# First attention of a four-layer kernel: who splits the weights, and when context copies, value copies and expert rounding are done in a pair step

## Chip, cores and metric

One core of one Trainium2 chip runs the whole kernel in one launch. The metric is the device time of that launch in microseconds, the median of several runs. A profiled execution gives the trace; its times are counted from the start of its span.

## What is computed

The input x has 16 batches of 64 tokens of 128 channels. Four layers follow one another, each added to x with a tanh gate. Only the first and a part of the fourth matter here:

```python
x = x + tanh(g_xattn[0]) * attention0(layernorm(x), ctx, ctx)   # 16 heads of 64, causal
x = x + tanh(g_ffn[0])   * experts0(layernorm(x))               # 8 experts, 176 hidden, top 2
x = x + tanh(g_xattn[1]) * attention1(layernorm(x), ctx)
x = x + tanh(g_ffn[1])   * block(layernorm(x))                  # quantised weights, experts 8 x 448
# quantised weights: groups of 128 values,
# wq = (clip(round(w / scale) + base, 0, 15) - base) * scale
```

The expert weights of the fourth layer come in 12 chunks of 128x896 (seven groups per partition). Each chunk is rounded long before it is used, beside the work of earlier layers.

## The kernel before

Every engine has its own list of instructions, written out by hand; semaphores tie the lists together. An instruction that waits holds all that stands behind it in its list.

**The first attention** goes over eight pairs of heads, j = 0 to 7 (HP0 = 8). Each product in float32 is made of three in a reduced format, so a weight and an input are split in a high and a low part. Step j computes scores, softmax and outputs of pair j while the projections for pair j + 1 (and the values for two pairs, in even steps) are made. Kinds of step: FIRST (j = 0), ODD (1, 3, 5), EVEN (2, 4, 6), LAST (7). In ScalarE's list slot is 1 for FIRST and EVEN, in VectorE's it is 0 for them.

- **TensorE** (pair_step, L971): scores into banks 0 and 1 (L935, L942), after both key copies; outputs of pair j - 1 into banks 6 and 7 (values0, L965), after both copies of transposed probabilities; a wait for the low part of the weights (a_w_l); in FIRST and EVEN 24 value products into banks 2 to 5; query projections into banks 2 and 3 (L995, L998), where the values' copies must be out of the banks; key projections into banks 6 and 7 (L1002, L1005), where ScalarE's and VectorE's copies of the outputs (the context) must be out; then the transposes of the normalised probabilities (L952).
- **ScalarE** (pair_step, L606): w_h, the high part of the next weights (L612), copies of transposed probabilities (L553), in odd steps m_round (L588), two exponentials (L543) with the context copy output_in (L603) between them, value copies (L598), query and key copies (L565, L570), in odd steps m_floor (L593).
- **VectorE** (pair_step, L1646): w_lo, the low part of the weights (L1525), maxima and subtractions (L1553, L1555), the context copy (L1655), sums and reciprocals (L1561, L1563), value copies (L1644), the maxima of a chunk (L1606), the key copy keys_in (L1530); then in FIRST and EVEN the minima and m_scales of chunk j // 2, in ODD and LAST the ranges of the fourth layer's own weights (L1567, L1568) and m_whole (L1637), which ends a chunk and adds one to the semaphore m_clip.
- **GpSimd** (L354): in odd steps m_scale (L340) and m_base (L348), then two normalisations of probabilities (L334).

A chunk n goes through VectorE's m_ranges and m_scales, GpSimd's m_scale, ScalarE's m_round, GpSimd's m_base, ScalarE's m_floor and VectorE's m_whole. Chunks 0 to 7 share two buffers, so chunk n may be loaded when chunk n - 2 has ended.

**The SP queue** issues nearly all transfers. Its list for this stage:

```python
def columns(j, slot):            # weights w0[j + 2] into the buffer of slot
    sp.wait_ge(s["a_w_l"], j + 1)
    ...
def weights_chunk(n):            # chunk n of the expert weights
    sp.wait_ge(s["m_clip"], n - 1)
    ...
for j in range(HP0 - 2):
    columns(j, j % 2)
    if j % 2:
        weights_chunk(2 + j // 2)
weights_chunk(5)
```

columns(j) also waits until the key and query copies of the step that used the buffer are out (a_act, a_dve). ScalarE's w_h of step j reads w0[j + 1], and waits for its transfer.

**Behind the eight pairs** come the output projection with the layer's norm, quantisation of the fourth layer's own weights (quant_scales, L1570; clips, L1595), and GpSimd's low part of the context (L369). In the first expert layer (M0 = 11 hidden tiles) TensorE makes gate and up products, ScalarE the silu (L698), VectorE the product (hidden, L1733), GpSimd the gating (L391), TensorE the down product (L1123); chunks 4 and 5 are rounded between these. SP brings gate rows for tile m + 4 (gate_rows, L289) and chunks 6 and 7.

Of the kernel before, what the change touches and what calls it, by code (L numbers as in the profile page):

```python
# [50 lines left out]
def build(nc, cst_d, vec_d, x_d, ctx_d, ctx2_d, w0_d, wo0_d, bias_d, gu0_d, d0_d, wx_d, wl_d, wm_d, out_d):  # L51
    with ExitStack() as ctx:
# [189 lines left out]
        def _(sp):  # L242
# [34 lines left out]
            weights_chunk(5)  # L277

# [18 lines left out]
            for m in range(M0 - 4):  # L297

                sp.wait_ge(s["f_hid"], 2 * m + 2)
                gate_rows(m + 4)  # L300
                if m in (5, 6):
                    weights_chunk(m + 1)
# [14 lines left out]
        def _(pool):  # L317
# [34 lines left out]

            rstd(0)
            for j in range(HP0):  # L354
                if j % 2:
                    m_scale(j // 2)
                    m_base(j // 2)
                for c in range(2):
                    normalise(2 * j, c, 8, S)
# [22 lines left out]
            def expert_step(m, slot, count, first):  # L382
                for c in range(2):
                    pool.wait_ge(s["f_h1"], 2 * m + c + 1)
                    if first:
                        pool.wait_ge(s["row0"], c + 1)
                    elif c == 0:
                        pool.wait_ge(s[f"rows_in{slot}"], count)
                    if not first:
                        pool.wait_ge(s["f_down"], 2 * m + c - 1)  # L390
                    nc.gpsimd.tensor_tensor(hid[:, c, :], hid1[:, c, :], rows[:, slot, 512 * c:512 * c + 512],  # L391
                                            ALU.mult).then_inc(s["f_hid"], 1)
                    if (m, c) in ((2, 1), (7, 0)):
                        m_scale(4 + m // 7, 0, 4)
                    if (m, c) in ((3, 0), (7, 1)):
                        m_scale(4 + m // 7, 4, MT)
                    if (m, c) in ((4, 0), (8, 1)):
                        m_base(4 + m // 7, 0, 4)
                    if (m, c) in ((4, 1), (9, 0)):
                        m_base(4 + m // 7, 4, MT)  # L400
# [130 lines left out]
        def _(sc):  # L531
# [74 lines left out]
            def pair_step(j, kind, slot):  # L606
# [9 lines left out]
                if j % 2:  # L616
                    m_round(j // 2)
                exp_half(2 * j, 0, 0.125)
                if kind == ODD or kind == LAST:
                    output_in(j)  # L620
                exp_half(2 * j, 1, 0.125)
                if slot == 1:
                    values_in(n + 1, 2, v_sb[:, 0:2, :, :].rearrange("p t s d -> p (t s d)"))
                    values_in(n + 3, 4, v_sb[:, 4:6, :, :].rearrange("p t s d -> p (t s d)"))
                if kind == EVEN:
                    output_in(j)
                if kind != LAST:
                    q = n + (4 if slot == 1 else 0)
                    queries_in(q + 1, 0, slot)
                    queries_in(q + 2, 1, slot)  # L630
                    keys_in(q + 3, slot)
                if j % 2:
                    m_floor(j // 2)
# [78 lines left out]
            for m in range(2, M0):  # L712
                silu(m, 0)
                if m in (4, 8):
                    m_round(4 + m // 8)
# [5 lines left out]
                if m in (5, 9):  # L721
                    m_floor(4 + m // 8)
# [735 lines left out]
        def _(dve):  # L1458
# [187 lines left out]
            def pair_step(j, kind, slot):  # L1646
                first, last = kind == FIRST, kind == LAST
                n = proj_base(j, slot == 1)
                if not last:
                    w_lo(j + 2, 1 - slot, SPLIT[kind])  # L1650
                softmax_in(2 * j, 8, S)
                if not first:
# [3 lines left out]
                        "p a (i c) -> p a i c", c=P)).then_inc(s["a_out_dve"], 1)  # L1656
                softmax_sum(2 * j, 0, 8, S)
                softmax_sum(2 * j, 1, 8, S)
                if slot == 0:
                    values_in(n + 2, 3, v_sb[:, 2:4, :, :].rearrange("p t s d -> p (t s d)"))  # L1660
# [9 lines left out]
                if slot == 0:  # L1670
                    m_ranges(j // 2, "min")
                    m_scales(j // 2, 0, 8)
                else:
# [3 lines left out]
                    m_whole(j // 2)  # L1677
# [109 lines left out]
            for m in range(1, M0):  # L1787
                hidden(m, 0)
                if m in (1, 5):
# [447 lines left out]
```

## Time and profile before

| | |
|---|---|
| median of 3 runs | 438.62 us (437.41 to 439.1) |
| the profiled execution | 439.06 us |
| its span | 437.2 us |
| mean granted TensorE clock | 0.98 |
| first attention's pair steps | about 15 to 107 us of the span |
| first expert layer | about 133 to 183 us |

The span is what the trace covers; the rest of the execution's time lies around it. Busy time of an engine counts its instructions, not its waits, register and semaphore work. In a timeline, brackets behind a row hold the idle time of the engine just before it and the instruction that ended it.

### The profile page before, as it was taken

To read this page: it belongs to the slowest core of one execution; us is meant where nothing else is said; L and a number is where in the kernel's file an instruction comes from. 1 tells how busy PE (TensorE), PEld (TensorE's weight loads), DVE (VectorE), ACT (ScalarE), POOL (GpSimd) and SP (SyncE) were. 2 spreads that over 40 slices of the span, in tenths; PEclk is the share of its full clock that TensorE was granted. 3 is DMA by queue.
4 is the path that set the end of the run, shared out by engine and by line. 5 is a ranking of instruction groups with operands and counts; after the bars stand their busy time and mean duration, and the time that the engine had idled before them with its cause. 6 is when DMAs were issued, how large, how long until landed. Compare 5 with 4: busy or idle time off the path is not lost.

```text
span 437.2 us, 8848 instructions
## 1 busy us (share of the span) xinstructions
PE 387.7 (89%) x3490; PEld 321.7 (74%) x3490; DVE 332.9 (76%) x729; ACT 203.6 (47%) x352; POOL 196.2 (45%) x201
## 2 busy tenths in 40 slices
PE   8888787889898999897777689998899899999996
PEld 3567565679766888764656577997788788878985
DVE  5778898989964674679999799995676977845445
ACT  3546575657552443341521555335735554544521
POOL 2123334343515877632753496964126533840220
PEclk9998999999998999999999599999999999999999
DMA  8612020101316222100000000004000000000001
GB/s 293 242 26 69 26 68 26 45 2 43 138 62 237 101 105 86 35 9 1 0 1 1 0 1 0 3 1 169 0 2 1 1 0 1 1 0 1 2 0 49
DMA packets 6663, 20.24 MB, mean 46 GB/s; under 512 B 984, under 2 KB 1240, under 8 KB 6368
## 3 DMA queue, kind: packets, MB, share of 16 engines
q1 hardware_dynamic: 6624, 19.70, 12.9%
q8 instruction: 27, 0.44, 0.4%
q14 instruction: 12, 0.10, 0.1%
HBM read 19.13 MB, written 0.56 MB: 45 GB/s over the span
## 4 chain that ended last, share of the span: by engine, by line
PE 45%; DVE 33%; POOL 8%; issue 7%; ACT 5%; DVEq 0%; POOLq 0%; ACTq 0%
PE ps L1423 9%; PE ps L197 6%; PE ps L198 5%; PE ps L191 4%; PE ps L1123 4%; PE ps L193 4%; PE ps L192 4%; DVE den L1561 2%; DVE qB L1637 2%; PE ps L881 2%; POOL stg L340 2%; DVE prob L1555 2%; PE ps L1245 2%; DVE q_min L1568 1%; DVE mx L1553 1%
## 5 line engine op out<-in xcount | busy, mean ns | idle before, releaser
L1423 PEld LDWEIGHTS ps<-q1s,hid 128*128 128x128 f32 (+1 forms) x512 | 63.8, 190 | 9.1 <-issue 4.5
L1423 PE MATMUL ps<-q1s,hid 128*128 128x128 f32 (+1 forms) x512 | 66.4, 277 | 1.3 <-DVE hid L2055 1.3
L2068 DVE SCALAR_TENSOR_TENSOR hid<-ps,msc,act 128x512 f32<-128x512 f32 x56 | 41.9, 749 | 31.3 <-PE ps L1423 25.1
L858 ACT ACTIVATE act<-ps,msc 128x512 f32<-128x512 f32 x56 | 38.2, 687 | 53.9 <-PE ps L198 51.6
L197 PE MATMUL ps<-xh,w13T 128*128 128x512 f32 x112 | 49.2, 439 | 4.1 <-ACT act L858 1.3
L198 PE MATMUL ps<-xl,w13T 128*128 128x512 f32 x112 | 44.1, 394 | 0.0
L505 POOL TENSOR_TENSOR room<-room,hid 128x512 f32<-128x512 f32 x14 | 17.9, 1279 | 54.6 <-DVE hid L2055 54.5
L334 POOL TENSOR_TENSOR prob<-prob,rden 128x512 f32<-128x512 f32 x24 | 24.7, 1044 | 37.7 <-DVE rden L1563 37.7
L391 POOL TENSOR_TENSOR hid<-hid,room 128x512 f32<-128x512 f32 x22 | 29.8, 1358 | 21.8 <-DVE hid L1733 10.5
L543 ACT ACTIVATE prob<-prob 128x512 f32<-128x512 f32 x26 | 16.3, 626 | 39.8 <-DVE prob L1950 23.1
L1733 DVE TENSOR_TENSOR hid<-act,ps 128x512 f32<-128x512 f32 x22 | 15.1, 686 | 22.6 <-ACT act L698 17.5
L445 POOL TENSOR_TENSOR qbd<-q1s,q2s 128x512 f32<-128x512 f32 x16 | 22.3, 1400 | 13.6 <-DVE q1s L1934 8.7
L197 PEld LDWEIGHTS ps<-xh,w13T 128*128 128x128 f32 x112 | 21.1, 189 | 9.5 <-ACT act L858 3.3
L1123 PEld LDWEIGHTS ps<-room,hid 128*128 128x128 f32 x176 | 23.4, 196 | 5.8 <-issue 2.1
L1123 PE MATMUL ps<-room,hid 128*128 (+1 forms) x176 | 24.3, 283 | 2.8 <-POOL hid L391 2.7
L698 ACT ACTIVATE act<-ps 128x512 f32<-128x512 f32 x22 | 13.0, 595 | 27.8 <-PE ps L193 27.8
L340 POOL TENSOR_TENSOR stg<-stg,m_recip 128x896 f32<-128x896 f32 (+2 forms) x10 | 14.3, 1430 | 22.7 <-DVE m_base L1631 22.7
L191 PE MATMUL ps<-xh,w_h 128*128 128x512 f32 x38 | 17.8, 469 | 5.9 <-ACT v_sb L598 2.4
L198 PEld LDWEIGHTS ps<-xl,w13T 128*128 128x128 f32 x112 | 21.2, 190 | 2.4
L328 POOL TENSOR_TENSOR rs<-ve,half 128x4 f32<-128x4 f32 x10 | 11.1, 1111 | 23.5 <-DVE ve L1484 14.1
L881 PE MATMUL ps<-still 128*128 128x512 bf16 x72 | 19.7, 420 | 1.3 <-POOL still L318 1.3
L1595 DVE TENSOR_SCALAR st<-st,q_lo,q_hi 128x128 f32<-128x128 f32 x52 | 19.3, 428 | 0.2
(263 smaller groups left out, 1042.2 us busy)
## 6 DMA issues: line engine op xcount, KB each, us to landing
room<-gates_dram SPq DMA_DIRECT2D x10, 512.0 KB, 5.0
stg<-wm_dram SPq DMA_DIRECT2D x8, 448.0 KB, 3.6
wst<-w_dram SPq DMA_DIRECT2D x8, 257.0 KB, 3.8
st<-wm_dram SPq DMA_DIRECT2D x4, 448.0 KB, 5.2
st<-wl_dram SPq DMA_DIRECT2D x1, 1280.0 KB, 9.2
room<-gu_dram SPq DMA_DIRECT2D x1, 1152.0 KB, 5.5
cT<-ctx_dram SPq DMA_DIRECT2D x2, 512.0 KB, 6.1
room<-d_dram SPq DMA_DIRECT2D x1, 704.0 KB, 6.7
```

The source lines that it names most:

```text
L191: nc.tensor.matmul(out, a_h, b_h, start=start, stop=False, skip_group_check=True)
L197: nc.tensor.matmul(out, a, b_h, start=True, stop=False, skip_group_check=True)
L198: return nc.tensor.matmul(out, a, b_l, start=False, stop=True, skip_group_check=True)
L334: nc.gpsimd.tensor_tensor(pr, pr, per_group(rden[:, nb * c:nb * (c + 1)], nb, w), ALU.mult).then_inc(s["a_norm"], 1)
L340: ins = nc.gpsimd.tensor_tensor(home(n)[:, a:b], home(n)[:, a:b], per_group(qm["recip"][:, n % 2, a:b], b - a, P), ALU.mult)
L391: nc.gpsimd.tensor_tensor(hid[:, c, :], hid1[:, c, :], rows[:, slot, 512 * c:512 * c + 512], ALU.mult).then_inc(s["f_hid"], 1)
L445: nc.gpsimd.tensor_tensor(qbd[:, 8 * (n % 2):8 * (n % 2) + 8, i, :], q1s[:, b % 2, :].rearrange("p (b q) -> p b q", q=S), q2s[:, b % 2, :] ...
L858: nc.scalar.activation(act[:, c, :], bank(c), ACT.Silu, scale=msc[:, g:g + 1]).then_inc(s["m_act"], 1)
L881: T.matmul(bank(b), still[:, 0:P], still[:], start=True, stop=True, skip_group_check=True)
L1123: ins = T.matmul(ps[:, 6 + c, P * t:P * t + P], hid[:, c, P * t:P * t + P], d, start=(first and t == 0), stop=last, skip_group_check=True)
L1423: ins = T.matmul(ps[:, 6 + c, P * t:P * t + P], hid[r, c, P * t:P * t + P], w2T[r, m, :], start=(m == lo and t == 0), stop=(m == hi), skip ...
L2068: V.scalar_tensor_tensor(hid[:, c, :], bank(2 + c), msc[:, g:g + 1], act[:, c, :], ALU.mult, ALU.mult).then_inc(s["m_up"], 1)
```

## The change

On GpSimd w_lo is put at the head of steps 0 to 6, and VectorE's w_lo is gone from the pair steps. ScalarE copies the context ahead of the exponentials and does a value copy (EVEN, FIRST) or a query copy (ODD) between them; VectorE does its first value copy ahead of the sums. Rounding of chunk j // 2 is spread over two steps: ranges, scales and m_scale stay, while m_round, m_base, m_floor and m_whole move to the next even step. For chunk 3 there is none, so these move into the first expert layer, at m = 2 to 4, where m_scale of chunk 4 comes half a step later. SP issues chunk 5 behind the gate rows of m = 3. The loop over columns and chunks 2 to 4 on SP is as before.

```diff
--- before.py
+++ after.py
@@ -274,8 +274,6 @@
                 columns(j, j % 2)
                 if j % 2:
                     weights_chunk(2 + j // 2)
-            weights_chunk(5)
-
 
             sp.wait_ge(s["y_ready"], 2)
             sp.dma_start(gu_all[:, 0:2], gu0_d[:, 0:2]).then_inc(s["gu_first"], 16)
@@ -298,8 +296,8 @@
 
                 sp.wait_ge(s["f_hid"], 2 * m + 2)
                 gate_rows(m + 4)
-                if m in (5, 6):
-                    weights_chunk(m + 1)
+                if m in (3, 5, 6):
+                    weights_chunk(5 if m == 3 else m + 1)
 
             sp.wait_ge(s["q_stats"], 1)
             sp.dma_start(wscR[0:64, :], wsc[64:128, :]).then_inc(s["scr_in"], 16)
@@ -350,11 +348,20 @@
                 if b == MT:
                     ins.then_inc(s["m_based"], 1)
 
+            def w_lo(n, slot, cols):
+
+                pool.wait_ge(s["a_w_h"], n)
+                nc.gpsimd.tensor_tensor(w_l[:, cols], wst[:, slot, cols], w_h[:, cols].bitcast(F32),
+                                        ALU.subtract).then_inc(s["a_w_l"], 1)
+
             rstd(0)
             for j in range(HP0):
+                if j < HP0 - 1:
+                    w_lo(j + 2, (j + 1) % 2, SPLIT[FIRST if j == 0 else ODD if j % 2 else EVEN])
                 if j % 2:
                     m_scale(j // 2)
-                    m_base(j // 2)
+                elif j > 0:
+                    m_base(j // 2 - 1)
                 for c in range(2):
                     normalise(2 * j, c, 8, S)
 
@@ -390,9 +397,13 @@
                         pool.wait_ge(s["f_down"], 2 * m + c - 1)
                     nc.gpsimd.tensor_tensor(hid[:, c, :], hid1[:, c, :], rows[:, slot, 512 * c:512 * c + 512],
                                             ALU.mult).then_inc(s["f_hid"], 1)
-                    if (m, c) in ((2, 1), (7, 0)):
+                    if (m, c) == (2, 0):
+                        m_base(3, 0, 4)
+                    if (m, c) == (2, 1):
+                        m_base(3, 4, MT)
+                    if (m, c) in ((3, 0), (7, 0)):
                         m_scale(4 + m // 7, 0, 4)
-                    if (m, c) in ((3, 0), (7, 1)):
+                    if (m, c) in ((3, 1), (7, 1)):
                         m_scale(4 + m // 7, 4, MT)
                     if (m, c) in ((4, 0), (8, 1)):
                         m_base(4 + m // 7, 0, 4)
@@ -613,24 +624,26 @@
                                          ACT.Copy).then_inc(s["a_w_h"], 1)
                 if kind != FIRST:
                     attT_copies(j - 1)
-                if j % 2:
-                    m_round(j // 2)
+                if kind == EVEN:
+                    m_round(j // 2 - 1)
+                if kind != FIRST:
+                    output_in(j)
                 exp_half(2 * j, 0, 0.125)
-                if kind == ODD or kind == LAST:
-                    output_in(j)
+                if slot == 1:
+                    values_in(n + 1, 2, v_sb[:, 0:2, :, :].rearrange("p t s d -> p (t s d)"))
+                elif kind == ODD:
+                    queries_in(n + 1, 0, slot)
                 exp_half(2 * j, 1, 0.125)
                 if slot == 1:
-                    values_in(n + 1, 2, v_sb[:, 0:2, :, :].rearrange("p t s d -> p (t s d)"))
                     values_in(n + 3, 4, v_sb[:, 4:6, :, :].rearrange("p t s d -> p (t s d)"))
+                    queries_in(n + 5, 0, slot)
+                    queries_in(n + 6, 1, slot)
+                    keys_in(n + 7, slot)
+                elif kind == ODD:
+                    queries_in(n + 2, 1, slot)
+                    keys_in(n + 3, slot)
                 if kind == EVEN:
-                    output_in(j)
-                if kind != LAST:
-                    q = n + (4 if slot == 1 else 0)
-                    queries_in(q + 1, 0, slot)
-                    queries_in(q + 2, 1, slot)
-                    keys_in(q + 3, slot)
-                if j % 2:
-                    m_floor(j // 2)
+                    m_floor(j // 2 - 1)
 
             pair_step(0, FIRST, 1)
             for i in range(HP0 // 2 - 1):
@@ -711,15 +724,15 @@
             gate_up_hi(4)
             for m in range(2, M0):
                 silu(m, 0)
-                if m in (4, 8):
-                    m_round(4 + m // 8)
+                if m in (2, 4, 8):
+                    m_round(3 if m == 2 else 4 + m // 8)
                 if m == M0 - 1:
                     sc.wait_ge(s["wx_in"], 16)
                     sc.wait_ge(s["f_gu"], 2 * M0)
                     nc.scalar.activation(wx_h, wx_st[:], ACT.Copy).then_inc(s["hi_set"], 1)
                 silu(m, 1)
-                if m in (5, 9):
-                    m_floor(4 + m // 8)
+                if m in (3, 5, 9):
+                    m_floor(3 if m == 3 else 4 + m // 8)
                 if m + 3 < M0:
                     gate_up_hi(m + 3)
 
@@ -1646,18 +1659,17 @@
             def pair_step(j, kind, slot):
                 first, last = kind == FIRST, kind == LAST
                 n = proj_base(j, slot == 1)
-                if not last:
-                    w_lo(j + 2, 1 - slot, SPLIT[kind])
                 softmax_in(2 * j, 8, S)
                 if not first:
 
                     dve.wait_ge(s["a_out"], 2 * j)
                     V.tensor_copy(of_tiles(big[:, bass.ds(j - 1, 1), :], 1), ps[:, 7:8, :].rearrange(
                         "p a (i c) -> p a i c", c=P)).then_inc(s["a_out_dve"], 1)
+                if slot == 0:
+                    values_in(n + 2, 3, v_sb[:, 2:4, :, :].rearrange("p t s d -> p (t s d)"))
                 softmax_sum(2 * j, 0, 8, S)
                 softmax_sum(2 * j, 1, 8, S)
                 if slot == 0:
-                    values_in(n + 2, 3, v_sb[:, 2:4, :, :].rearrange("p t s d -> p (t s d)"))
                     values_in(n + 4, 5, v_sb[:, 6:8, :, :].rearrange("p t s d -> p (t s d)"))
                     m_ranges(j // 2, "max")
                 if not last:
@@ -1670,11 +1682,12 @@
                 if slot == 0:
                     m_ranges(j // 2, "min")
                     m_scales(j // 2, 0, 8)
+                    if not first:
+                        m_whole(j // 2 - 1)
                 else:
                     if j == 1:
                         dve.wait_ge(s["wl_in"], 16)
                     group_range(st, qs, 5 * (j // 2), 5 * (j // 2) + 5)
-                    m_whole(j // 2)
 
             pair_step(0, FIRST, 0)
             for i in range(HP0 // 2 - 1):
@@ -1786,6 +1799,8 @@
             gate_up_lo(3)
             for m in range(1, M0):
                 hidden(m, 0)
+                if m == 4:
+                    m_whole(3)
                 if m in (1, 5):
                     m_ranges(4 + m // 5, "max")
                 if m == 6:
```

## Rows read from the trace of the kernel before

**Rows 1.** The page's part 1: busy time, share of the span, instructions.

```profile
PE 387.7 (89%) x3490; PEld 321.7 (74%) x3490; DVE 332.9 (76%) x729; ACT 203.6 (47%) x352; POOL 196.2 (45%) x201
```

**Rows 2.** Busy time by pair step: PE, PEld, DVE, ACT, POOL; clock, DMA.

```profile
27.20:37.54 10.34, 8.25 (x151) 6.38 (x152) 8.34 (x20) 5.99 (x10) 5.47 (x4) 0.83 0.01 2
37.54:49.11 11.57, 9.97 (x177) 8.05 (x175) 10.54 (x18) 6.44 (x12) 2.05 (x2) 1.00 0.20 65
49.11:58.73 9.62, 7.09 (x150) 5.06 (x151) 8.89 (x21) 6.02 (x11) 5.49 (x4) 1.00 0.11 30
58.73:69.71 10.98, 9.90 (x177) 8.05 (x175) 9.97 (x17) 6.86 (x13) 2.05 (x2) 1.00 0.20 67
```

**Rows 3.** The chain that ended last, in order of time, 48 to 60 us.

```profile
48.25 0.75 DVE room L1530
...
53.37 1.04 ACT stg L588
```

**Rows 4.** Timeline of TensorE: start, duration, line, what; idle before, releaser.

```profile
20.74 0.50 PE L191 MATMUL ps<-xh,w_h 128*128 128x512 f32 x1 [0.93 <-ACT v_sb L598]
...
55.47 0.50 PE L191 MATMUL ps<-ch,w_h 128*128 128x512 f32 x1 [1.95 <-ACT room L603]
...
66.45 0.50 PE L191 MATMUL ps<-xh,w_h 128*128 128x512 f32 x1 [0.66 <-DVE v_sb L1644]
```

**Rows 5.** Timeline of the SP queue, 39 to 42 us.

```profile
39.78 0.33 SPq L269 DMA_DIRECT2D stg<-wm_dram  x1
40.21 0.37 SPq L263 DMA_DIRECT2D wst<-w_dram  x1
```

**Rows 6.** The page's part 6: transfers, size, median us to landing.

```profile
stg<-wm_dram SPq DMA_DIRECT2D x8, 448.0 KB, 3.6
wst<-w_dram SPq DMA_DIRECT2D x8, 257.0 KB, 3.8
```

**Rows 7.** Timelines of ScalarE and VectorE around step 3, and VectorE's in step 7.

```profile
48.31 0.42 ACT L612 ACTIVATE w_h<-wst 128x256 fp32r<-128x256 f32 x1
...
51.38 0.42 DVE L1525 TENSOR_TENSOR w_l<-wst,w_h 128x256 fp32r<-128x256 f32 x1
...
99.31 1.08 DVE L1637 SCALAR_TENSOR_TENSOR qB<-stg,m_base 128x896 bf16<-128x896 f32 x1
```

**Rows 8.** Groups by line and shape, 58.73 to 79.3 us: busy, mean ns.

```profile
L334 POOL TENSOR_TENSOR prob<-prob,rden 128x512 f32<-128x512 f32 x4 | 4.1, 1046 | 6.9 <-DVE rden L1563 6.9
...
L1561 DVE TENSOR_REDUCE den<-prob 128x8 f32<-128x512 f32 x4 | 2.7, 670 | 0.1
...
L543 ACT ACTIVATE prob<-prob 128x512 f32<-128x512 f32 x4 | 2.5, 624 | 3.0 <-DVE prob L1555 3.0
...
L965 PE MATMUL ps<-attT,v_sb 64*64 64x64 f32 x128 | 2.2, 218 | 0.0
L553 ACT ACTIVATE attT<-ps 128x512 f32<-128x512 f32 x4 | 2.2, 603 | 0.0
```

**Rows 9.** Timelines of VectorE and GpSimd where both are at work.

```profile
101.67 2.35 DVE L1685 COPY wsc<-q_scale 128x8 f32<-128x8 f32 x1
...
101.64 2.35 POOL L369 TENSOR_TENSOR cl<-cT,ch 128x1024 fp32r<-128x1024 f32 x1 [2.37 <-ACT ch L645]
...
181.13 2.16 DVE L1637 SCALAR_TENSOR_TENSOR qB<-stg,m_base 128x896 bf16<-128x896 f32 x1
```

**Rows 10.** Stretches of 1 us; behind the POOL count the granted clock.

```profile
34.00:35.00 1.00, 1.00 (x3) 0.75 (x3) 0.89 (x3) 1.00 (x3) 1.00 (x2) 0.50 0.00 0
...
37.00:38.00 1.00, 1.00 (x8) 0.62 (x6) 1.00 (x3) 1.00 (x3) 0.00 (x0) 0.99 0.00 0
```

**Rows 11.** Expert layer: a stretch by engine; chunk 6 on SP with its landing.

```profile
140.00:160.00 20.00, 20.00 (x125) 17.67 (x124) 13.54 (x23) 8.37 (x15) 14.49 (x13) 1.00 0.28 101
...
L269 SPq DMA_DIRECT2D stg<-wm_dram x1: 367/367/367, 160.7 to 160.7; - x1
...
DMA to landing us min/median/max: 8.8/8.8/8.8
```

## The prediction

> **What bounds the kernel now.** I read the page's first part for the whole span, then the first attention cut at its pair steps, then the chain of waits inside one odd step, then the SP queue. Over the span TensorE is busiest, VectorE next [rows 1]. The change lies in the first attention (span 15 to 107 us) and in the first expert layer behind it. Cut where TensorE starts each step's scores [rows 2], an odd step (j = 1, 3, 5) takes 10.34, then 9.62 us, an even one (j = 2, 4) 11.57, then 10.98 us (the steps j = 5 and 6 repeat the last two). No engine fills a step: in the odd one TensorE works 7.1 of 9.6 us. So waits set it. The chain through the odd step [rows 3] runs: VectorE's key copy at 48.25, minima and scales of an expert chunk, GpSimd's m_scale, ScalarE's m_round at 53.37, exponential and context copy; only then come the key projections (TensorE stood still for 1.95 us before 55.47 [rows 4]), key copy, ranges and m_whole. The step waits for the rounding of expert weights. In the even step value copies hold TensorE (0.66 us before 66.45) [rows 4].
>
> **The SP queue decides, I think.** Its list is unchanged here: columns(0), columns(1), chunk 2, columns(2), columns(3), chunk 3, columns(4), columns(5), chunk 4. chunk n waits until n - 1 m_wholes are done. Before, m_whole(0) ends step 1, chunk 2 is issued at 39.78, columns(2) right behind it at 40.21 [rows 5]; such a transfer lands 3.8 us later in the median [rows 6], at 44.0, and ScalarE's w_h of step 3 starts at 48.31, 4.3 us after that [rows 7]. The change moves m_whole(0) to the tail of step 2, behind minima and scales. columns(2) brings w0[4], which step 3's w_h reads at the start of that step; it is queued behind a chunk whose condition is now met only after step 3 has begun. The same holds for chunk 3, columns(4) and step 5. Step 1 (columns(0)), the even steps (columns(3) and (5) have a whole step to land) and step 7 (no w_h) are free of it. No circle arises: m_whole needs nothing from the late weights.
>
> **Part by part.** Durations without a group come from the groups by line [rows 8].
>
> First pair (j = 0): TensorE waited 0.93 us for a value copy behind both exponentials [rows 4]; between them it is free. The keys' end and with it the bias product come some 1.15 us earlier (0.93 and a hand-over). w_lo on GpSimd: the nearest row is its subtraction of 128x1024 in 2.35 us [rows 9], so 1.2 us for 512 columns and 0.6 us for 256, against 0.42 for 256 on VectorE [rows 7]. It runs while TensorE is at scores and outputs (2.5 us a step), so its cost is 0; without that cover it would be 0.2 to 0.5 us a step. ScalarE's copy ahead of it is where it was.
>
> Odd step, no late weights (j = 1): VectorE's softmax starts 0.4 us sooner without w_lo, the exponential follows the subtraction instead of m_round (1.2 us saved on ScalarE), and the context copy no longer waits. What is late next is VectorE's own context copy, behind both subtractions, and its two sums. Key copy ends 1.1 us earlier counted from the step's start: -1.1. In later odd steps m_whole (1.08 [rows 7]) stands ahead of the softmax, which takes back more than w_lo's 0.42 gives; unstalled they would take 10.05, +0.4 on 9.62.
>
> Even step: m_whole and w_lo no longer stand ahead of the softmax, and both value copies come before they are needed, so TensorE runs from values to keys without a hole: scores and outputs 2.55, 24 value products 3.0, 12 projections 2.9, key copy, 0.85 to the next scores, with m_max on VectorE 0.2 late: 9.7. That is -1.87 for j = 2, -1.3 for j = 4 and 6. m_round and m_floor of the previous chunk fill time in which ScalarE waits for the outputs: 0.
>
> Up to step 3 that is -1.15 - 1.1 - 1.87 = **-4.1 us**.
>
> Odd steps 3 and 5: let K be the start of VectorE's key copy that ends the even step; scores start at K + 0.86 [rows 2, 3]. Minima and scales take till K + 3.13 [rows 3, 7], m_whole 1.08: K + 4.2. SP issues the chunk 0.03 later, the columns 0.43 behind it [rows 5], landing 3.8 us later [rows 6]: w_h starts at K + 8.5. Behind w_h on ScalarE are queued the transposed probabilities, the context copy and both exponentials; behind w_lo on GpSimd m_scale and both normalisations; TensorE waits for outputs, then for the projections. From w_h on: w_h 0.42 [rows 7], two copies 1.1 (they overlap by 0.1), 64 output products 1.1, context copy 0.6, exponential 0.6, query copy 0.6 (both of 512 columns, as the copies), exponential 0.6, sum 0.7, reciprocal 0.2, normalisation 1.05, transposes 0.5: 7.5. The next scores start at K + 16.0, so the step takes 15.1 instead of 9.6: **+5.5 us each**, with 1.3 given back by the even step: 2 x 4.2 = +8.4. In it TensorE stands still about 7 us. The granted clock fell to 0.50 (the lower level, 1.2 GHz) after the idle before 33.58 and was back at full by 37 [rows 10], though it stayed up after the like idle before 55.47. At that level twelve projections cost some 1.6 us more, of which the chain through the normalisations covers 1.1: I put +0.5 each, **+1.0**; bounds 0 and 1.6 each.
>
> Here the Trainium skill gives another landing. DMA: Bandwidth & Descriptors, section on the anatomy of one DMA, fits 2.0 us plus bytes over 436 GB/s for transfers that GpSimd issues: 2.6 us for 257 KB, an estimate by which the sum would be 2.4 us lower. The trace has 3.8 for just these [rows 6], so it disagrees here, and the row decides.
>
> Last pair (j = 7): m_whole(2) delays the softmax by 1.0, m_round no longer delays the exponentials, m_whole(3) leaves the tail (1.08) [rows 7]. VectorE's scales then start 0.4 earlier, and wsc's copy, which took 2.35 us beside GpSimd's 2.35 us subtraction [rows 9], comes ahead of it; but the clips behind meet that subtraction, half a microsecond later than before. -0.7; bounds -2.3 (all of the hold gone) and +1.0 (m_whole(2) and m_scale(3) hold each other off).
>
> Expert layer: TensorE is busy 20.00 of 20 us there, VectorE 13.5, GpSimd 14.5, ScalarE 8.4 [rows 11]: it sets the pace, and the others have room. Added are m_base(3) in halves (about 1.8 on GpSimd), m_round, m_floor (1 each on ScalarE) and m_whole(3) (1.08); m_scale(4) comes half a step later: cost 0. On SP chunk 5 now stands behind gate_rows(7), ahead of gate_rows(8); it is issued after m_whole(3) at m = 4 and wanted by the maxima at m = 5. With the chunks' median landing of 3.6 us [rows 6] it is about in time. The upper bound is the landing of 8.8 us that chunk 6 had among row transfers [rows 11], some 5 us late, of which what TensorE has in hand covers 2: +3.
>
> Sum: -4.1 + 8.4 + 1.0 - 0.7 = +4.6 us. The profiled execution took 439.06, span 437.2 and 1.86 around it; that gives 443.7. The median of the runs is 438.62, 0.44 lower: **443.3**.
>
> **Rivals.** (a) *Faster.* The columns aren't late: what decides is whether columns(2) is issued before about K - 3.5. Then steps 3 and 5 take 10.05, their pairs give -0.9 each: -4.1 - 1.8 - 0.7 = -6.6, 432.0. For it speaks that every other edit shortens a wait; against it, m_whole would have to end 8 us before the place where the diff puts it. 0.08. (b) *Stalled, but paid for*: landing 1.2 us sooner each time, the full -2.3 in the last pair, no clock loss: 4.6 - 2.4 - 1.6 - 1.0 = -0.4, 438.2, and up to 440.8 with one of them missing. All must come together: 0.10. (c) *Slower than forecast*: the clock at its lower level costs 1.6 each (+2.2), or chunk 5 lands late in the expert layer (+3), or the early gains are half (+2). One and a half of these on 443.3: 447, 0.20. One rule counts here. VectorE instructions beside GpSimd were held: m_whole took 2.16 instead of 1.08 at 181.13 [rows 9]. GPSIMD Engine Reference of the Trainium skill, Key points, says the two contend where VectorE reads two SBUF inputs or runs in a two-port mode; by it w_lo on GpSimd hurts only beside such instructions, and the trace agrees. In the new order reductions and PSUM copies stand there, so (c) takes only the meeting of m_whole with m_scale from it. (d) the forecast: 0.62.
>
> **Numbers.** About 0.5% (2.2 us) is what a measurement can tell from no change: 436.4 to 440.8 is the same. Faster 0.08 (a), same 0.10 (b), slower 0.82 (c, d). Range 438.7 to 448.5: from (b) with little missing to (c) with one of its terms and half of another; it leaves out (a).
>
> **What would show it.** On SP, chunk 2 and columns(2) issued within 0.5 us behind the first m_whole, some 3 us after step 3's scores began; ScalarE idle for 7 us ahead of w_h in steps 3 and 5, released by the columns' transfer; odd steps near 10, 15 and 15 us, even ones near 9.7; m_whole(3) gone from the last pair. I am wrong if step 3's w_h waits for nothing, if even steps stay at 11, or if the expert layer shows idle on TensorE.

## The result and the profile after

The changed kernel took 447.33 us in the median (446.5 to 448.68) beside 438.50 for the kernel before on the same chip: 1.020 times as long, 95% interval 1.0174 to 1.0227. That is 8.8 us more. The profiled execution has a span of 446.0 us against 437.2.

The page's first part says little, as before: every engine is busy for nearly the same time [rows 1].

```profile
PE 391.6 (88%) x3490; PEld 327.1 (73%) x3490; DVE 330.0 (74%) x722; ACT 204.1 (46%) x352; POOL 203.8 (46%) x209
```

The stretches do. First attention, cut where TensorE starts each pair's scores, for j = 1 to 6 (the columns of [rows 2]; the last but two is the granted clock):

```profile
25.55:34.69 9.14, 7.04 (x151) 5.08 (x152) 8.76 (x20) 4.71 (x8) 4.28 (x4) 1.00 0.01 4
34.69:44.28 9.59, 9.40 (x176) 8.04 (x174) 7.90 (x15) 7.19 (x11) 4.23 (x4) 1.00 0.01 3
44.28:60.55 16.27, 8.24 (x150) 6.57 (x151) 9.83 (x21) 5.87 (x11) 4.99 (x5) 0.79 0.18 62
60.55:70.15 9.60, 9.40 (x176) 8.05 (x174) 8.20 (x15) 7.20 (x11) 4.24 (x4) 1.00 0.01 2
70.15:86.29 16.14, 8.96 (x151) 7.14 (x151) 9.20 (x20) 6.07 (x11) 4.73 (x5) 0.79 0.18 62
86.29:95.89 9.60, 9.40 (x177) 8.05 (x174) 8.88 (x16) 7.58 (x13) 4.54 (x4) 1.00 0.01 3
```

Even steps and step 1 are shorter than in [rows 2]; steps 3 and 5 take 16.27 and 16.14 us, with the same number of instructions as step 1, and the clock at 0.79. The chain of waits through step 3 (start, duration, what) shows why:

```profile
43.52 0.66 DVE room L1543
...
46.64 1.00 DVE qB L1650
47.65 0.02 issue
47.66 0.33 SPq L269
...
48.09 3.60 DMA wst<-w_dram
51.70 0.02 issue
51.72 0.42 ACT w_h L623
52.14 0.98 ACT attT L564 x2
53.12 0.04 issue
53.16 1.98 PE ps L978 x64
```

VectorE's key copy (L1543), m_whole (L1650, writes qB), then on SP the chunk (L269) and only behind it the columns (L263, wst), whose landing releases w_h (L623). In [rows 3] that transfer is on no chain. TensorE's timeline in the same step:

```profile
44.81 1.16 PE L955 MATMUL ps<-room,qbd 64*64 64x64 f32 x64
53.16 1.98 PE L978 MATMUL ps<-attT,v_sb 64*64 64x64 f32 x64 [7.19 <-ACT attT L564]
55.07 0.79 PE L191 MATMUL ps<-xh,w_h 128*128 128x512 f32 x1
```

It stands still for 7.19 us, and then its outputs take 1.98 us (1.11 elsewhere) and a projection 0.79. Stretches of 1 us show the granted clock:

```profile
49.00:50.00 1.00, 0.00 (x0) 0.00 (x0) 0.96 (x2) 0.00 (x0) 0.00 (x0) 0.84 0.89 333
50.00:51.00 1.00, 0.00 (x0) 0.00 (x0) 0.28 (x1) 0.00 (x0) 0.00 (x0) 0.50 1.00 343
...
56.00:57.00 1.00, 1.00 (x5) 0.72 (x4) 0.67 (x1) 0.57 (x2) 0.00 (x0) 0.74 0.00 0
57.00:58.00 1.00, 1.00 (x6) 0.82 (x5) 0.26 (x3) 1.00 (x3) 0.67 (x1) 1.00 0.00 0
```

It fell to its lower level (0.50, 1.2 GHz) inside the idle and was at full again from 57 us on, when the outputs and most of the query projections were done.

In the last pair VectorE's scale copy is no longer held (timeline of VectorE, 0.17 us for 2.35 in [rows 9]):

```profile
106.92 0.17 DVE L1698 COPY wsc<-q_scale 128x8 f32<-128x8 f32 x1
```

But TensorE has an idle of 2.21 us there, and the clock is low behind it (its timeline, then a stretch of 1 us):

```profile
104.49 1.12 PE L965 MATMUL ps<-cst,prob 128*128 128x128 f32 x4 [2.21 <-POOL prob L332]
```

```profile
105.00:106.00 1.00, 1.00 (x6) 1.00 (x5) 0.90 (x4) 0.36 (x1) 0.43 (x1) 0.50 0.00 0
```

In the expert layer VectorE's m_whole of chunk 3 and GpSimd's m_scale of chunk 4 hold each other (1.73 for 1.08; 1.69 for 384 columns, when 512 had taken 1.25), and TensorE waits for GpSimd's gating; VectorE waits 0.74 us for chunk 5 (timelines of the engines, each in order of time):

```profile
154.88 1.25 POOL L338 TENSOR_TENSOR stg<-stg,m_recip 128x512 f32<-128x512 f32 x1
156.60 1.73 DVE L1650 SCALAR_TENSOR_TENSOR qB<-stg,m_base 128x896 bf16<-128x896 f32 x1
157.33 1.69 POOL L338 TENSOR_TENSOR stg<-stg,m_recip 128x384 f32<-128x384 f32 x1
160.43 1.15 PE L1136 MATMUL ps<-room,hid 128*128 x8 [0.42 <-POOL hid L398]
162.97 1.09 DVE L1619 TENSOR_REDUCE m_max<-stg 128x7 f32<-128x896 f32 x1 [0.74 <-DMA stg<-wm_dram]
```

### The profile page after: what moved, and what is told of

The parts are those of the page before. It is cut to its first block, busy times and chain, and to the rows that moved or that the text cites. A ratio compares the mean times of both kernels' runs of the same rounds, so it can differ in the third digit from the quotient of the medians.

```text
span 446.0 us, 8849 instructions
## 1 busy us (share of the span) xinstructions
PE 391.6 (88%) x3490; PEld 327.1 (73%) x3490; DVE 330.0 (74%) x722; ACT 204.1 (46%) x352; POOL 203.8 (46%) x209
## 4 chain that ended last, share of the span: by engine, by line
PE 46%; DVE 31%; POOL 9%; issue 8%; ACT 3%; DMA 2%; SPq 0%; DVEq 0%; POOLq 0%; ACTq 0%
PE ps L1436 9%; PE ps L197 6%; PE ps L198 5%; PE ps L1136 3%; PE ps L1050 3%; PE ps L191 2%; DVE den L1574 2%; DVE prob L1568 2%; PE ps L894 2%; PE ps L193 2%; PE ps L1258 2%; PE ps L192 2%; DVE mx L1566 2%; POOL prob L332 2%; DVE qB L1650 2%
## 5 line engine op out<-in xcount | busy, mean ns | idle before, releaser
L978 PE MATMUL ps<-attT,v_sb 64*64 64x64 f32 x512 | 10.7, 242 | 14.2 <-ACT attT L564 14.2
L978 PEld LDWEIGHTS ps<-attT,v_sb 64*64 64x64 f32 x512 | 9.8, 156 | 14.6 <-ACT attT L564 14.5
```

The source lines that it names most:

```text
L978: ins = T.matmul(ps[d, 6 + tp, o:o + S], v_sb[r, 2 * i + b, slot, d], attT[r, 4 * h + i, S * b:S * b + S], start=True, stop=True, skip_gro ...
```

## The experiments

Every kernel was profiled once and timed in three rounds. e1 to e4 ran on one chip, e5 to e8 and e9 to e12 on two others; the kernel before took 438.98, 439.18 and 438.56 us there, and each ratio is taken on its own chip. The table cuts each profile at the same events: "last" runs from the last pair's scores to VectorE's first residual, "norm" from there to the first silu, "experts" from there to the first expert layer's residual, "rest" from there to the span's end. One profile is one execution: where its clock falls differ, it can lie some us from the median (e12's is the fastest of its ten runs, 3.3 below the median, and e1's the slowest of its ten, 2.1 above), so verdicts rest on stretches whose clock is known, or on medians.

| kernel | median us | ratio to before (95%) | j = 0, 1, 2 | j = 3, 5 | j = 4, 6 | last | norm | experts | rest |
|---|---|---|---|---|---|---|---|---|---|
| before | 438.50 | 1 | 12.14 10.34 11.57 | 9.62 9.60 | 10.98 11.00 | 16.54 | 19.21 | 57.15 | 254.0 |
| changed | 447.33 | 1.0174-1.0227 | 10.98 9.14 9.59 | 16.27 16.14 | 9.60 9.60 | 17.10 | 19.34 | 58.00 | 255.7 |
| e1 columns first | 437.80 | 0.9955-0.9992 | 10.97 9.13 9.60 | 10.51 10.50 | 10.07 11.34 | 17.23 | 20.64 | 58.07 | 255.6 |
| e2 late columns only | 449.23 | 1.0223-1.0273 | 12.13 9.65 11.00 | 13.85 13.19 | 11.68 11.70 | 16.53 | 20.50 | 57.10 | 254.2 |
| e3 w_lo only | 439.17 | 0.9987-1.0024 | 12.11 10.24 10.83 | 9.52 9.50 | 11.15 11.14 | 16.54 | 20.49 | 57.00 | 253.9 |
| e4 filler in the stall | 445.76 | 1.0140-1.0186 | 10.97 9.13 9.60 | 14.81 14.97 | 9.60 9.60 | 17.18 | 20.65 | 58.09 | 255.6 |
| e5 round 4 later | 437.72 | 0.9966-1.0010 | 10.98 9.14 9.60 | 10.10 10.50 | 9.60 10.07 | 15.78 | 20.50 | 57.72 | 255.5 |
| e6 fillers | 434.08 | 0.9860-0.9926 | 10.98 9.14 9.60 | 10.10 10.09 | 9.60 9.60 | 15.77 | 19.36 | 58.10 | 255.4 |
| e7 m_whole in odd steps | 435.35 | 0.9885-0.9955 | 10.98 9.12 9.60 | 9.51 9.51 | 10.45 10.69 | 16.08 | 20.49 | 58.10 | 255.6 |
| e8 w_lo back | 440.10 | 1.0008-1.0054 | 10.97 9.47 9.60 | 11.92 12.32 | 9.60 10.58 | 17.20 | 19.36 | 58.03 | 256.0 |
| e9 all together | 433.09 | 0.9852-0.9910 | 10.98 9.13 9.60 | 9.09 9.09 | 9.60 9.59 | 15.16 | 19.35 | 58.83 | 255.8 |
| e10 chunk 3 in last pair | 436.76 | 0.9960-0.9997 | 10.98 9.13 9.60 | 10.51 10.50 | 10.57 10.30 | 17.56 | 19.20 | 56.90 | 254.2 |
| e11 before with fillers | 445.08 | 1.0089-1.0177 | 12.11 11.17 11.00 | 12.76 12.76 | 11.00 10.91 | 16.53 | 19.20 | 57.14 | 254.1 |
| e12 value copies late | 441.29 | 1.0019-1.0080 | 12.12 9.13 10.58 | 10.10 10.10 | 10.58 10.56 | 15.77 | 19.35 | 57.85 | 255.0 |

### The stall of steps 3 and 5

**e1** takes the changed kernel and lets SP issue each columns() ahead of the chunk:

```diff
             for j in range(HP0 - 2):
                 columns(j, j % 2)
-                if j % 2:
-                    weights_chunk(2 + j // 2)
+                if j in (3, 5):
+                    weights_chunk(2 + j // 4)
+            weights_chunk(4)
```

(the order is columns 0 to 3, chunk 2, columns 4 and 5, chunks 3 and 4.)

> The changed kernel with SP's list reordered: columns(0) to (3), chunk 2, columns(4), columns(5), chunk 3, chunk 4. My theory (columns queued behind a chunk whose condition comes late): step 3's and 5's w_h wait for no transfer, these steps fall from 16.3 and 16.1 to 10.05 us and nothing else changes, so 447.3 - 12.3 = 435.0 us. Rival 1 (the steps are long because w_lo and its GpSimd work stand in the way, the queue only follows): above 445. Rival 2 (the moved m_whole costs the odd steps more than 0.4 each): 436 to 439.

437.80 us, 9.5 less. columns(2), which step 3 needs, now goes out at 33.35 us instead of 48.09, chunk 2 only at 47.51, and ScalarE's w_h of step 3 waits for nothing (timelines of SP and of ScalarE):

```profile
33.35 0.33 SPq L263 DMA_DIRECT2D wst<-w_dram  x1
...
47.51 0.33 SPq L269 DMA_DIRECT2D stg<-wm_dram  x1
...
43.78 0.40 ACT L624 ACTIVATE w_h<-wst 128x256 fp32r<-128x256 f32 x1
```

Steps 3 and 5 take 10.5, not 16.2. One reordered line of SP's list carries more than the whole loss. It stayed 2.8 us above what I expected, inside rival 2's 436 to 439: steps 3 and 5 are 0.9 longer than before. At full clock they take 10.10 (step 3 of e5, both of e6 and e12), so about 0.5 of it is the moved m_whole, as forecast, and 0.4 the clock. The profile has new falls of the clock in steps 3 to 6, the last pair and the norm, and the last two columns of the table did not move.

**e2** does the reverse: the kernel before, where only SP waits longer ahead of columns(2) and columns(4):

```diff
+                if j in (2, 4):
+                    sp.wait_ge(s["m_stats"], j // 2 + 1)
                 columns(j, j % 2)
```

> The kernel before with one suspected cost added: on SP, columns(2) and columns(4) also wait until the scales of the next chunk are done (K + 3.1, K the start of VectorE's key copy). Theory: w_h of steps 3 and 5 starts at about K + 6.5 and the step lasts from there 8.5 to 9.8 us (m_round is still ahead of the exponentials, clock down): steps of 14.2 to 15.4 instead of 9.6, 438.6 + 9 to 12 = 448 to 451 us. Rival (a late transfer is mostly covered by the softmax that VectorE does meanwhile): under 443.

449.23 us, inside the 448 to 451 expected. Late columns alone, with nothing else of the change, cost 10 to 11 us. Less of it than expected lies in the two steps themselves (13.85 and 13.19 us, not 14.2 to 15.4); steps 4 and 6 behind them grew by 0.7 each, and the norm by 1.3, where the clock fell.

**e4** asks how much of the stall is clock. TensorE gets products that write a scratch bank and change no result, ahead of the outputs of steps 3 and 5:

```diff
+                if j in (3, 5):
+                    keep_busy(2, 32)
```

> The changed kernel with 32 products on the zero tile (6.8 us, the page's 0.42 us entries pipelined at 0.21) between scores and outputs in steps 3 and 5, which fill TensorE's idle 7.2 us there. Theory (the granted clock falls because of that idle and costs 1.3 us in each stalled step, 8.8 instead of 7.5 us from w_h to the next scores): the clock stays at 1.00 there, -2.6 us, 444.7 us. Rival (those steps last 8.8 us for reasons that the clock has no part in): 447.3 or, with the filler running over, above.

445.76 us, 1.6 less than the changed kernel, where 2.6 was expected. The two steps gave those 2.6, but the clock fell in the norm instead, which took 1.3 longer. The steps, with the clock now at 1.00 all through:

```profile
44.20:59.01 14.81, 14.01 (x182) 8.28 (x183) 9.83 (x21) 5.88 (x11) 5.00 (x5) 1.00 0.20 68
...
68.61:83.58 14.97, 14.00 (x182) 8.26 (x183) 9.82 (x21) 5.87 (x11) 5.00 (x5) 1.00 0.21 68
```

So of 16.27 and 16.14 us, 1.46 and 1.17 were the low clock; the rest of the stall is the transfer.

### w_lo

**e3** moves only w_lo to GpSimd, in the kernel before:

```diff
+                if j < HP0 - 1:
+                    w_lo(j + 2, (j + 1) % 2, SPLIT[FIRST if j == 0 else ODD if j % 2 else EVEN])
-                if not last:
-                    w_lo(j + 2, 1 - slot, SPLIT[kind])
```

(the first lines on GpSimd, the others on VectorE)

> The kernel before with w_lo of the pair steps alone moved to GpSimd. Theory (hidden behind scores and outputs, VectorE's softmax starts 0.3 to 0.6 us sooner, which only the even steps can use): -0.4 in three even steps, 437 to 438 us. Rival (it is late for the projections, or holds or is held by VectorE): +0.2 to +0.5 a step, 440 to 442 us.

439.17 us: no change, and not the 437 to 438 expected. **e8** puts it back on VectorE in e1's order (the same lines the other way).

> e1 with w_lo of the pair steps back at the head of VectorE's step. Theory (w_lo costs nothing on GpSimd, and on VectorE it stands ahead of the softmax that the odd step now waits for): +0.33 in each of the odd steps 1, 3, 5, +0 to 0.2 in even ones (VectorE idle there), 438.8 to 439.3 us. Rival (its place is worth nothing, as in e3): 437.8.

440.10 us, 2.3 more than e1 and more than both forecasts; steps 3 and 5 take 11.92 and 12.32. Timelines of VectorE and of GpSimd:

```profile
47.09 1.09 DVE L1649 SCALAR_TENSOR_TENSOR qB<-stg,m_base 128x896 bf16<-128x896 f32 x1
48.09 1.91 DVE L1537 TENSOR_TENSOR w_l<-wst,w_h 128x256 fp32r<-128x256 f32 x1
...
47.26 2.46 POOL L339 TENSOR_TENSOR stg<-stg,m_recip 128x896 f32<-128x896 f32 x1 [3.41 <-DVE m_base L1643]
```

With m_whole ahead of it w_lo lands beside GpSimd's m_scale and takes 1.91 us, not the 0.42 of [rows 7] (m_scale takes 2.46 in e1 too, where it meets m_whole alone). TensorE, which needs w_lo, waited 2.61 us for it, and its clock was low behind that wait. The Trainium skill (GPSIMD Engine Reference, Key points) names VectorE instructions with two SBUF inputs as the ones that contend with GpSimd, and w_lo is one: the trace agrees, at 1.5 us for this instruction. On GpSimd w_lo and m_scale stand in one list and can't meet. Its move is worth nothing in the old order and some 2 us in the new one.

### Where the value copies go

**e12** puts them back behind both exponentials and both sums, in e1:

```diff
-                if slot == 1:
-                    values_in(n + 1, 2, ...)
-                elif kind == ODD:
+                if kind == ODD:
                     queries_in(n + 1, 0, slot)
                 exp_half(2 * j, 1, 0.125)
                 if slot == 1:
+                    values_in(n + 1, 2, ...)
```

> The order with the columns first, and the value copies back behind both exponentials (ScalarE) and behind both sums (VectorE); context copies stay first and the rounding stays moved. Theory: the value copies among exponentials gave the 1.15 us of the first pair and about two thirds of what the even steps gained, so the first pair goes from 11.0 to 12.1 and steps 2, 4 and 6 from 9.6 and 10.1 to about 10.9: 437.8 + 1.1 + 3.3 = 442. Rival: the context copy and the moved m_whole alone free the even steps, then only the first pair gets longer: 439.

441.29 us. The first pair is back at 12.12 and even steps at 10.58, at full clock: this edit gave the whole 1.15 us of the first pair and 1.0 of each even step. The other 0.4 of steps 4 and 6 is left, by subtraction, to the context copy and the moved rounding; no run parts these two.

### m_whole and the expert layer

**e7** puts m_whole of the previous chunk behind the ranges of the next odd step instead of ahead of the softmax, in e1:

```diff
-                    if not first:
-                        m_whole(j // 2 - 1)
+                    if j > 1:
+                        m_whole(j // 2 - 1)
```

> e1 with m_whole of the previous chunk behind the ranges of the odd step instead of ahead of its softmax. Theory (1.08 us of m_whole stands on the odd step's path, and in the even step VectorE has 1.3 us to spare ahead of the maxima): steps 3 and 5 fall from 10.5 to 9.6 or less, step 4 stays, the last pair stays (m_whole(2) changes its place on the same path): -1.5 to -2, 436 us. Rival (TensorE or GpSimd is as late as VectorE in the odd step): 437.8.

435.35 us, 2.4 less than e1, and better than expected: steps 3 and 5 take 9.51.

**e5** moves m_round and m_base of chunk 4 half a step later in the expert layer, to free the meeting seen at 157 us:

```diff
-                if m in (2, 4, 8):
-                    m_round(3 if m == 2 else 4 + m // 8)
+                if m in (2, 8):
+                    m_round(3 if m == 2 else 5)
                 ...
                 silu(m, 1)
+                if m == 4:
+                    m_round(4)
```

> e1 with chunk 4's m_round in the first expert layer put behind the second silu of m = 4 instead of ahead of it, and its m_base half a step later. Theory (the +0.9 us that the expert layer took in the changed kernel comes from ScalarE waiting in m_round(4) for m_scale(4), which VectorE's m_whole(3) had held, with the silu behind it): the stretch from the first silu to the next layer's residual falls from 58.1 to 57.2 us, 436.9 us. Rival (the products themselves are late because GpSimd has too much to do there): 437.8, the stretch stays at 58.

437.72 us. The layer gave 0.35 of 0.9 us, and the kernel as a whole nothing: inconclusive. **e10** undoes the whole of that part of the change in e1: chunk 3 is finished in the last pair, chunk 5 issued and chunk 4 scaled as before (m_base(3), m_floor(3) and m_whole(3) go back like m_round).

```diff
+                if kind == LAST:
+                    m_round(3)
...
-                if m in (2, 4, 8):
-                    m_round(3 if m == 2 else 4 + m // 8)
+                if m in (4, 8):
+                    m_round(4 + m // 8)
```

> The order with the columns first, but chunk 3 of the expert weights is rounded whole in the last pair, as in the kernel before, and chunk 5 is issued and chunks 4 and 5 are rounded in the expert layer as there. Theory A (the rounding moved into the expert layer costs the 0.9 us there, and its different order also sets off the falls of the clock some 43 and 118 us behind that layer's residual): the stretch from silu to the next residual goes from 58.0 back to 57.2, and the rest of the kernel from 251.0 back to 249.4. Theory B (the later 1.6 us have nothing to do with that layer's edits): 57.2, but 251 stays. In both the last pair grows by 1.0 to 1.5 us. A: 437.8 + 1.2 - 0.9 - 1.6 = 436.5; B: 438.1.

436.76 us by the median, near theory A's number; but its ratio of 0.998 is e1's (0.997) within both intervals, so the total can't tell A from B. The layer is back at 56.90 us: the five kernels that finish chunk 3 in the last pair (before, e2, e3, e10, e11) take 56.9 to 57.2 us there, the nine others 57.7 to 58.8. The last pair took 17.56 us, 1.8 more than the 15.77 of e12 and e6 at the same full clock (e1's 17.23 had a fall in it), and not the 1.0 to 1.5 I expected.

The column "rest" is split at the same place, 253.9 to 254.2 against 255.0 to 256.0, and that looks like theory A; the rows say otherwise. TensorE in the third layer, in the changed kernel:

```profile
235.99 0.38 PE L1254 MATMUL ps<-caub,idb 128*128 128x512 bf16 x1 [1.87 <-DVE prob L1965]
236.20 2.39 PE L1258 MATMUL ps<-room,qbd 128*128 128x64 f32 x16
238.35 0.77 PE L197 MATMUL ps<-xh,wqR 128*128 128x512 f32 x1
```

the same three groups in the kernel before, after the same idle of 1.87 us:

```profile
228.89 0.38 PE L1241 MATMUL ps<-caub,idb 128*128 128x512 bf16 x1 [1.87 <-DVE prob L1950]
229.11 1.89 PE L1245 MATMUL ps<-room,qbd 128*128 128x64 f32 x16
230.81 0.48 PE L197 MATMUL ps<-xh,wqR 128*128 128x512 f32 x1
```

and in e10 and in e9, again after 1.87 us:

```profile
226.06 1.89 PE L1262 MATMUL ps<-room,qbd 128*128 128x64 f32 x16
227.77 0.61 PE L197 MATMUL ps<-xh,wqR 128*128 128x512 f32 x1
```

```profile
221.49 3.38 PE L1267 MATMUL ps<-room,qbd 128*128 128x64 f32 x16
224.63 0.77 PE L197 MATMUL ps<-xh,wqR 128*128 128x512 f32 x1
```

All ten kernels that contain the change have a fall of the clock here, e10 too; before, e2, e3 and e11 have none. What it costs goes with when it sets in behind the first of these groups: 2.1 us behind in e10 (0.3 us of delay), 1.8 in e6 (0.6), 1.4 in the changed kernel (0.9), 1.2 in e12 (1.1), 0.3 in e9 (1.9; there it also lasted longer). A second fall, at 312 us, delayed the changed kernel by another 0.8; e9 and e12, which finish chunk 3 in the expert layer, don't have it. So "rest" follows the clock, and e10 is low in it because its fall came late and it has no second one. Nothing here ties that to where chunk 3 is finished. Why the kernels with the change have the first fall, after an idle as long as before, stays open.

### Fillers

**e6** puts filler products into e1 where TensorE waited: 7 ahead of the wait for VectorE's context copy and 4 behind the last projection of odd steps, 9 in the last pair, 7 ahead of the second norm's transposes.

```diff
                 project(6, P, ch, cl, 0).then_inc(s["a_proj"], 1)
+                if odd:
+                    keep_busy(4, 7)
                 ...
                 project(7, P, ch, cl, 1).then_inc(s["a_proj"], 1)
+                if odd:
+                    keep_busy(4, 4)
```

> e1 with products on the zero tile in four of TensorE's idle places: 7 ahead of the second key projection and 4 ahead of the transposes in odd steps and the last pair's like, 9 ahead of the last pair's first transposes, 7 ahead of the second norm transposes. Theory (e1 came out at 437.8 instead of 435.0 because the granted clock fell four times more, at 52, 72, 96 and 117 us, after idles of 1 to 2 us): these falls vanish, step 4 gets back to 9.6, steps 3, 5 to 10.05, step 6 to 9.6, the last pair to 16.5, the norm stretch to 19.3: -0.9 -0.5 -1.7 -0.7 -1.3 = -5, 433 us. Rival (the falls only come elsewhere, or the fillers delay what they stand ahead of): 437 or above.

434.08 us, 3.7 less than e1 and, at 0.989, faster than both kernels. TensorE in step 3; e1 had an idle of 1.73 us at the second of these rows:

```profile
49.91 1.46 PE L895 MATMUL ps<-still 128*128 128x512 bf16 x6
51.58 0.50 PE L191 MATMUL ps<-ch,w_h 128*128 128x512 f32 x1 [0.22 <-DVE room L1673]
```

The clock reads 1.00 in every pair step; steps 3 to 6 went from 42.4 to 39.4 us, the last pair from 17.23 to 15.77, the norm from 20.64 to 19.36.

**e11** gives the kernel before the same fillers at the same projections.

> The kernel before, with the same filler products as e6 (11 in each odd step, 9 in the last pair, 7 ahead of the second norm's transposes), which write scratch banks and change no result. Theory: in the kernel before only the fall of the clock at 33 us and the one at 136 us can be cured by them, so it gains 1.0 to 1.5 us: 437.3. Rival: the fillers are worth what they gave in the changed kernel (3.7 us), then 435, and nearly all of e6's gain would be had without the change.

445.08 us: 6.5 slower, against both theories. Its TensorE in step 3:

```profile
55.12 0.50 PE L191 MATMUL ps<-ch,w_h 128*128 128x512 f32 x1 [1.95 <-ACT room L603]
...
56.15 2.56 PE L881 MATMUL ps<-still 128*128 128x512 bf16 x6
58.15 0.99 PE L191 MATMUL ps<-ch,w_h 128*128 128x512 f32 x1
```

In the old order the idle lies ahead of the *first* key projection, where ScalarE's context copy is late; my fillers stand behind it, in front of a projection that could have run. They cover no wait, lengthen the chain, and in steps 3 and 5 run partly at the low clock (3.1 us more a step; in step 1, at full clock, 1.5 more than e2's 9.65). What well-placed fillers would give the kernel before was not tried, so how much of e6's gain needs the change is open.

**e9** is e6 with e7's m_whole and e5's later m_round.

> The order with the columns first, with the filler products of e6 and also m_whole behind the ranges in odd steps and m_round of chunk 4 half a step later. Theory: odd steps 3 and 5 go from 10.1 to about 9.5 us, as in the run that moved m_whole alone, and the fillers keep TensorE's clock up, so steps 4 and 6 and the last pair stay at 9.6, 9.6 and 15.8; the expert stretch gives 0.4. That is 434.1 less 1.2 to 1.6: 432.5 to 433. Rival: the steps are already set by what is behind them, and each gain comes back as an idle in the next stretch: 434.

433.09 us, ratio 0.988: the fastest of all (its interval overlaps e6's). Steps 3 and 5 take 9.09, less than the 9.5 expected; the expert layer, which was to give 0.4, got 0.7 longer than e6's (58.83), for a reason that wasn't looked into.

## Why the prediction was right, and where it missed

It forecast 443.3 us, slower, through SP's queue; it is 447.33, slower, through SP's queue. The mechanism is shown from both sides (e1, e2). But the sum was 4.2 us short in the profiled execution (+8.8 for +4.6), and that is near rival (c)'s 447. Step by step:

- **Early steps, -4.1.** The three terms were -1.15, -1.1 and -1.87; measured -1.16, -1.20, -1.98. In the last two part is luck. In the kernel before the clock was low in step 1 [rows 10], which also held up step 2; e2 runs these two steps in the old order at full clock and has 9.65 and 11.00 us for 10.34 and 11.57. Against these the order gave 0.5 and 1.4; the other 1.3 us is a fall that the changed execution didn't have, and the waits that I named for step 1 give only half of their term. Scores also began 0.5 us sooner, a start that varies from 14.4 to 15.2 over the profiles and isn't the change's. e12 shows the first pair's term to be the value copies.
- **When w_h starts.** K + 8.5 was forecast; K is 43.44, w_h started at 51.72, K + 8.28. The transfer took 3.60 us from issue. The other landing, 2.6 us by the Trainium skill (DMA: Bandwidth & Descriptors), would have had it one microsecond sooner. I had called the trace at odds with it, and that was a misreading: the 3.8 of [rows 6] is a median over eight transfers, some alone, some behind others. In the pair steps columns that go out alone landed after 2.6 to 2.8 us, near that figure, in the kernel before as in e1; behind a chunk they took 3.4 to 4.0. So a chunk issued 0.43 us ahead costs the columns about one microsecond more.
- **Steps 3 and 5, +5.5 each without clock.** That made them 15.1 us; e4, at full clock, has 14.81 and 14.97. Right within 0.3. Unstalled 10.05 was forecast; e6 and e12 have 10.10.
- **Clock, +0.5 each.** Mis-sized. It cost 1.46 and 1.17 (e4), inside the bound of 1.6. I had let the low clock touch the twelve projections, and part of it be covered. In fact it took the output products first (1.98 for 1.11), which stand on the chain with nothing beside them. Short by 1.6 in all.
- **Even steps, -1.3 each.** -1.38 and -1.40.
- **Last pair, -0.7.** Measured +0.56, and still the step was right at full clock: 15.77 in e12 and e6, 0.77 under before. The term had left out this pair's clock: behind the idle of 2.21 us it was low from 104 to 107 us. The same idle of 2.21 us is in e12, and there the clock stayed up. Short by 1.3.
- **Expert layer, 0.** Measured +0.85, and e10 takes it back. TensorE was full there, but GpSimd's gating stood right ahead of it: "the others have room" looked at busy time, not at what m_whole and m_scale do to each other (1.73 and 1.69 us). The bound I gave, a chunk 5 some 5 us late, wasn't it: VectorE waited 0.74 us for it. I had named an idle of TensorE there as a sign of being wrong, and this step was: behind those products TensorE waited 0.42 us for the gating, and from that place on it was 0.6 to 0.8 us behind its old pace, about what m_scale's second half took too long (1.69 us, and 0.82 in e10, where it meets no m_whole).
- **Behind it, nothing forecast.** Measured +1.7: two falls of the clock, 0.9 and 0.8. e10 has the first of them too, so neither is shown to come from the expert-layer part.

Rival (a), faster at 432.0, is near what the change does once the columns are in time and the clock stays up: e6 has 434.08 (e9's 433.09 holds a further edit). Without fillers (e1) it is 437.8.

## What to carry to other kernels

When work is moved later on one engine, look in every queue for an item that waits for its end, and for what stands behind that item: here a prefetch needed at once was queued behind one that had time, and swapping them was worth 9.5 us. Cost a stall together with the clock that it takes away, at the first products behind it and not at an average. Compare a stretch of two kernels only where its clock is the same, or a fall that one execution happened to have passes for a gain of the edit. A filler belongs directly ahead of the wait it covers; at the same projections it gained 3.7 us in one order of the work and cost 6.5 in another.

## What the runs showed that I had not expected

- Idles of 1 to 2 us, not only the 7 us ones, were followed by the lower clock level in some places and executions and not in others: after the same 1.87 us, 1.89, 2.39 or 3.38 us for the same 16 products, the less the later the fall set in; after the same 2.21 us, a low clock in one kernel and a full one in another. Times seem to scatter with it: e12's ten runs go from 437.94 to 442.59, e6's four from 433.44 to 434.94.
- A 0.42 us subtraction on VectorE took 1.91 us beside GpSimd, and a 128x8 copy 2.35 [rows 9] or 0.17, by what GpSimd was doing: the price of a small instruction is set by its neighbour.
